# Closing the tail's inverse transform along w on TensorE, with VectorE in place of GpSimd

## What was changed

In the tail, TensorE makes sum and difference itself: for each form and each half of w it adds the products of the even and the odd part in one bank, with the odd matrix negated for the second half, which the host now passes as a third matrix. That is eight 384-column products for a unit, where there were four. ScalarE copies the two sine banks to SBUF, and VectorE combines them with the cosine banks in PSUM (`combine`). GpSimd has no work in the tail. The combining of a unit now precedes the `unfold_h` of the unit before it. ScalarE and VectorE wait for GpSimd's last unit before they enter the tail. The split of the matrices at the start is made in two pieces, since the array has a third matrix.

```diff
-        iw = sb("iw", [128, 2, 2, 128])
+        iw = sb("iw", [128, 2, 3, 128])
...
             def inv_alone(j):
-                for tile in range(4):
-                    inv_tile(j, tile)
+
+                pe.wait_ge(v_in[j.slot], j.uses(1, 2))
+                if j.first >= ALONE + 2:
+                    pe.wait_ge(vp_done, j.count(1, -1))
+                for form in (1, 0):
+                    lone = form == 1 and j.first % GUNITS == 0
+                    for v in range(2):
+                        bank = inv_bank(j, 2 * form + v)
+                        for cols, rows in (((slice(0, GC), 0), (slice(GC, PAIR), 1)) if lone
+                                           else ((slice(0, PAIR), form),)):
+                            for o in range(2):
+                                mm = nc.tensor.matmul(bank[:, cols], iw[:, rows, o + o * v],
+                                                      vmov[:, j.slot, form, o, cols], start=o == 0, stop=o == 1)
+                        mm.then_inc(inv_mm, 1)
...
             def inv_alone(j):
                 if j.first < WUNITS:
-                    for form in range(2):
-                        inv_even(j, form)
+                    if j.first >= ALONE + 2:
+                        act.wait_ge(vp_done, j.count(1, -1))
+                    for v in range(2):
+                        act.wait_ge(inv_mm, j.count(4, v + 1))
+                        nc.scalar.activation(vw_of(j)[1][:, v * PAIR:(v + 1) * PAIR], inv_bank(j, 2 + v)[:, 0:PAIR],
+                                             ACT.Copy).then_inc(vev_done, 1)
                 store_y(act, j - 2)
...
             walk(act, unit)
+            act.wait_ge(vp_done, ALONE)
             walk_w(act, inv_alone, ALONE, ALONE + 4, WUNITS, WUNITS + 2)
...
+            def combine(j):
+
+                dve.wait_ge(yt_rows, j.count(2, 0 if j.first == ALONE else -2))
+                for v in range(2):
+                    dve.wait_ge(vev_done, j.count(2, v + 1))
+                    dve.wait_ge(inv_mm, j.count(4, v + 3))
+                    bank = inv_bank(j, v)[:, 0:PAIR]
+                    c = bank.rearrange("p (r e c) -> p r e c", r=ROWS, e=2)
+                    s = vw_of(j)[1][:, v * PAIR:(v + 1) * PAIR].rearrange("p (r e c) -> p r e c", r=ROWS, e=2)
+                    to = vp_of(j)[:, :, :, v]
...
+                    else:
+                        nc.vector.tensor_tensor(to[:, 0].rearrange("p r e c -> p r (e c)"),
+                                                c.rearrange("p r e c -> p r (e c)"),
+                                                s.rearrange("p r e c -> p r (e c)"), ALU.add)
+                        nc.vector.tensor_tensor(to[:, 1, ::-1, 0], c[:, :, 0], s[:, :, 0], ALU.subtract)
+                        last = nc.vector.tensor_tensor(to[:, 1, ::-1, 1], s[:, :, 1], c[:, :, 1], ALU.subtract)
+                last.then_inc(vp_done, 1)
+
             def inv_alone(j):
-                for tile in range(4):
-                    inv_step(j, tile)
+                if j.first == ALONE:
+                    unfold_h(j - 1)
+                if j.first < WUNITS:
+                    combine(j)
+                if j.first > ALONE:
+                    unfold_h(j - 1)
...
             walk(dve, unit)
+            dve.wait_ge(vp_done, ALONE)
             walk_w(dve, inv_alone, ALONE, ALONE + 2, WUNITS, WUNITS + 1)
...
             walk(pool, unit)
-            walk_w(pool, unfold_p, ALONE, ALONE + 2, WUNITS, WUNITS)
...
+    inv_w = np.concatenate([inv_w, -inv_w[:, :, 1:2]], axis=2)
```

More of the change, by code:

```diff
@@ L548, in inv_tile @@
                 bank = inv_bank(j, tile)
-                alone = j.first >= ALONE
                 split = inv_split(j)
@@ L552, in inv_tile @@
                     pe.wait_ge(v_in[j.slot], j.uses(1, 2))
[L553 to L562, removed]
+                if split:
+                    pe.wait_ge(inv_lo_done, j.count(4, tile + 1 - 4 * INV_SPLIT))
+                if o:
+                    pe.wait_ge(vev_done, j.count(2, form + 1))
+                elif 2 * j.first + form >= 1:
+                    pe.wait_ge(vw_done, j.count(2, form))
                 lone = form == 1 and j.first % GUNITS == 0
@@ L773, in prepare @@
                 dve.wait_ge(wconst_in, 2 * DMA)
[L774 to L778, removed]
+                pairs = [(whole[:, f, 0:2].rearrange("p o s -> p (o s)"), parts[:, :, f].rearrange("p a o s -> p a (o s)"))
+                         for whole, parts in ((fw, fw_parts), (iw, iw_parts)) for f in range(2)]
+                for whole, parts in pairs:
                     prep(nc.vector.tensor_copy(parts[:, 0], whole))
@@ L879, in unfold_w @@
                 if form == 0 and j.first >= 1:
-                    dve.wait_ge(vp_done, j.count(1, 0 if j.first <= ALONE else -1))
+                    dve.wait_ge(vp_done, j.count(1, 0))
                 odd, to = inv_bank(j, 2 * form + 1), vw_of(j)[form]
@@ L927, in fwd_alone @@
                 fold_p(dve, nc.vector, k + 2)
-            def inv_alone(j):
-                for tile in range(4):
-                    inv_step(j, tile)
+            def combine(j):
[7 more added lines that the diff above has]
+                    to = vp_of(j)[:, :, :, v]
+                    if j.first % GUNITS == 0:
+                        nc.vector.tensor_copy(to[:, 0, 0], c[:, 0])
+                        nc.vector.tensor_copy(to[:, 1, 1], s[:, 0])
+                        nc.vector.tensor_tensor(to[:, 0, 1], c[:, 1], s[:, 1], ALU.add)
+                        nc.vector.tensor_tensor(to[:, 1, 0, 0], c[:, 1, 0], s[:, 1, 0], ALU.subtract)
+                        last = nc.vector.tensor_tensor(to[:, 1, 0, 1], s[:, 1, 1], c[:, 1, 1], ALU.subtract)
+                    else:
[5 more added lines that the diff above has]
+                last.then_inc(vp_done, 1)
+            def inv_alone(j):
+                if j.first == ALONE:
[4 more added lines that the diff above has]
+                    unfold_h(j - 1)
             prepare_ones()
@@ L949, in unfold_p @@
                 if j.first >= 1:
-                    pool.wait_ge(yt_rows, j.count(2, 0 if j.first <= ALONE else -2))
+                    pool.wait_ge(yt_rows, j.count(2, 0))
                 source, to = vw_of(j), vp_of(j)
@@ L980, in _ @@
             walk(pool, unit)
-            walk_w(pool, unfold_p, ALONE, ALONE + 2, WUNITS, WUNITS)
-PREPARED = 28
+PREPARED = 30
 def dft_constants():
```

## The program it belongs to

```python
xf = jnp.fft.rfft2(x.astype(jnp.float32), axes=(1, 2), norm='ortho')
xf = xf.reshape(B, H, W // 2 + 1, nb, bs)               # nb 8, bs 96
xs = jnp.stack([xf.real, xf.imag], axis=-1)
sub = xs[:, lo:hi, :kept_modes]                         # all modes
o1 = jax.nn.relu(compl_mul_add_act(sub, w1, b1))
o2 = jnp.zeros_like(xs).at[:, lo:hi, :kept_modes].set(compl_mul_add_act(o1, w2, b2))
o2 = softshrink(o2, 0.01)
xc = (o2[..., 0] + 1j * o2[..., 1]).reshape(B, H, W // 2 + 1, C)
out = jnp.fft.irfft2(xc, s=(H, W), axes=(1, 2), norm='ortho').astype(dtype)
return out + bias                                       # bias is x
```

## Where the time went without the edit

| what | value |
|---|---|
| time, median of 3 | 5832.29 us |
| profiled execution | 5829.62 us, span 5827.8 us |
| TensorE busy | 5692.6 us, 98% of the span |
| VectorE, ScalarE, GpSimd busy | 72%, 53%, 56% |
| tail, 5650 to 5700 us: TensorE / VectorE / ScalarE / GpSimd busy | 30.97 / 27.15 / 7.26 / 26.96 us of 50 |
| the same stretch: granted clock, DMA share | 0.74, 0.85 |

### One profiled run, no edit

How to read it: one execution, slowest core, us unless ns; L and a number is a source line. 1 busy time by engine, 2 the same in 40 slices (tenths; PEclk the granted TensorE clock), 3 DMA queues, 4 the chain that set the end, 5 groups by cost and what they waited for, 6 DMA issues and landing times.

```text
span 5827.8 us, 114234 instructions
## 1 busy us (share of the span) xinstructions
PE 5692.6 (98%) x33586; PEld 4955.0 (85%) x33586; DVE 4196.2 (72%) x6652; ACT 3115.8 (53%) x5913; POOL 3246.1 (56%) x2632
## 2 busy tenths in 40 slices
PE   8999999999999999999999999999999999999975
PEld 4799998888888888888888888888888888999942
DVE  7777767777777777777777777777777776788865
ACT  3566655555555555555555555555555555566621
POOL 4444446666666666666666666666666664222245
PEclk9999999999999999999999999999999999999987
DMA  9755557777777777777777777777777776555577
GB/s 269 231 173 173 169 170 219 220 215 216 216 217 215 227 214 213 225 219 213 222 214 216 216 227 214 214 224 217 213 221 207 224 219 195 170 168 166 170 203 211
DMA packets 1922372, 1215.86 MB, mean 209 GB/s; under 512 B 1131570, under 2 KB 1921570, under 8 KB 1922084
## 3 DMA queue, kind: packets, MB, share of 16 engines
q1 hardware_dynamic: 1850244, 1185.62, 68.6%
q10 hardware_dynamic: 71840, 26.75, 1.7%
HBM read 608.06 MB, written 603.98 MB: 208 GB/s over the span
## 4 chain that ended last, share of the span: by engine, by line
PE 95%; issue 2%; POOL 1%; DVE 1%; DVEq 0%; POOLq 0%; DMA 0%; SPq 0%; ACT 0%; ACTq 0%
PE h_bank L462 15%; PE l_bank L497 12%; PE l_bank L496 12%; PE fwd_bank L541 9%; PE inv_bank L567 9%; PE l_bank L477 8%; PE l_bank L479 6%; PE l_bank L481 6%; PE ih_even L509 5%; PE ih_odd L509 5%; PE l_bank L483 4%; PE h_bank L534 1%; PE inv_bank L571 1%; PE fwd_bank L538 1%; PE fwd_bank L534 1%
## 5 line engine op out<-in xcount | busy, mean ns | idle before, releaser
L744 POOL TENSOR_TENSOR pf<-hf 128x384 f32<-128x384 f32 x856 | 870.7, 1048 | 1304.6 <-DVE wmov L807 1304.6
L653 ACT ACTIVATE above<-l_bank,minus2l 128x384 f32<-128x384 f32 x1032 | 599.8, 581 | 1035.2 <-PE l_bank L497 1035.2
L858 DVE SCALAR_TENSOR_TENSOR shrunk<-l_bank,above 128x384 f32<-128x384 f32 x1032 | 573.4, 556 | 802.3 <-ACT above L653 802.0
L462 PE MATMUL h_bank<-fh,sin 128*96 128x128 f32 x8256 | 1069.8, 272 | 2.7 <-DMA sin<-s_scratch 2.7
L462 PEld LDWEIGHTS h_bank<-fh,sin 128*96 128x96 f32 x8256 | 1010.1, 162 | 4.0 <-issue 3.3
L496 PE MATMUL l_bank<-m,hid 97*128 97x192 f32 x4128 | 1009.3, 325 | 0.3 <-DVE shrunk L858 0.3
L497 PE MATMUL l_bank<-m,hid 96*128 96x192 f32 x4128 | 1007.9, 325 | 0.0
L961 POOL TENSOR_TENSOR vp<-vw 128x768 f32<-128x768 f32 x232 | 434.6, 1873 | 994.1 <-DVE vw L883 994.1
L496 PEld LDWEIGHTS l_bank<-m,hid 97*128 97x128 f32 x4128 | 752.5, 190 | 208.0 <-issue 0.6
L864 DVE TENSOR_TENSOR spec_lo<-h_bank,spec_hi 96x512 fp32r<-96x512 f32 x1032 | 708.5, 687 | 301.2 <-ACT spec_hi L660 297.8
L718 POOL TENSOR_TENSOR hf<-xt 128x384 f32<-128x384 f32 x476 | 827.7, 1739 | 149.8 <-DVE wmov L744 94.5
(11 more groups left out here) (109 smaller groups left out, 9436.0 us busy)
## 6 DMA issues: line engine op xcount, KB each, us to landing
sin<-s_scratch SPq DMA_DIRECT2D x1032, 192.0 KB, 3.5
s_scratch<-wout SPq DMA_DIRECT2D x512, 384.0 KB, 3.4
vmov<-s_scratch SPq DMA_DIRECT2D x512, 384.0 KB, 3.9
s_scratch<-sout SPq DMA_DIRECT2D x1016, 192.0 KB, 2.8
xt<-in_x SPq DMA_DIRECT2D x1008, 192.0 KB, 3.2
out_dram<-yt SPq DMA_DIRECT2D x874, 192.0 KB, 4.2
out_dram<-yt ACTq DMA_DIRECT2D x134, 192.0 KB, 2.4
xt<-in_x SPq DMA_DIRECT2D x32, 96.0 KB, 3.0
```

Of the source, the lines that this page charges most:

```text
L462: mm = nc.tensor.matmul(bank, sin[:, slot, b, tile, e], fh[:, e, matrix], start=True, stop=True)
L744: last = vec.tensor_tensor(to[:, form, :, :, e].rearrange("p v r c -> p r v c"), hf[:, 0, e], hf[:, 1, e, ::-1], alu)
```

## On the chip

Faster: a run takes 0.73% less time than it did.

The changed kernel takes 5790.03 us (median of 4 runs, 5787.87 to 5790.87) against 5832.14 us: 0.9927 of the time before, 95% interval 0.9910 to 0.9944, or 42 us less. The forecast was 5796 us, 5780 to 5820 us.

The account below looks back on a forecast made before the run. It took transfers (5.5 us a unit) to bound the changed tail, TensorE close behind; with slot waits 5.6 to 5.7 us. 32 times 1.15 us saves 37 us, entrance and drain about cancelling: 5796 us, 8 in 10 between 5780 and 5820.

Parts of the forecast that it names:

- a ring through two engines: Tail before: VectorE forms sums and differences, GpSimd joins them, VectorE joins the halves; 6.8 us a unit, about 217 us.
- the opening: Tail: the change takes GpSimd out of the round between the engines and doubles TensorE's products from four to eight.
- The forecast's waits: Kernel before: GpSimd idled 201.6 us for VectorE's odd part, VectorE 47.1 us for GpSimd.
- TensorE's doubled products: Tail after: eight 384-column products a unit, 0.64 us each at full clock, 5.13 us a unit.
- The strongest way to the other side: Tail: gaps keep TensorE at its lower clock, 10.25 us a unit, 5942 us; chance of slower by over 0.2%: 0.06.
- A half-size difference: VectorE in the tail: estimated 0.35 us each, four a unit, within about 4.4 us a unit, below TensorE.
- the mis-sized term: Tail transfers: 1.57 MB a unit at 286 GB/s when full, 5.5 us a unit, becoming the limit.
- the wait for a slot: Tail: loads still wait for the unit two before to leave its slot, so 5.6 to 5.7 us a unit.
- Entrance and drain: Tail's ends: waiting for GpSimd's last unit may cost 2 us; the drain without GpSimd's joining gives about as much back.
- the forecast's tail: The 32 units of the tail: 1.15 us less each, 37 us less in all.

## Review

### Why the prediction was right

**What made the tail slow: right, and it is the main cause.** The forecast said that the tail ran at the pace of a ring through two engines, 6.8 us a unit, and that TensorE waited behind it. The rows of the kernel before show one round (start us, us, engine, line, idle before), merged from the timelines of GpSimd and VectorE:

```profile
5681.22 1.81 POOL L961 TENSOR_TENSOR sout<-above,shrunk 128x768 f32<-128x768 f32 x1 [3.11 <-DVE shrunk L883]
5681.44 0.55 DVE L883 TENSOR_TENSOR vw<-vev,fwd_bank 128x384 f32<-128x384 f32 x1
5682.98 1.00 POOL L962 TENSOR_TENSOR sout<-above,shrunk 128x384 f32<-128x384 f32 x1
5683.94 1.00 POOL L963 TENSOR_TENSOR sout<-shrunk,above 128x384 f32<-128x384 f32 x1
5685.07 1.82 DVE L895 TENSOR_TENSOR yt<-sout 128x768 f32<-128x768 f32 x2 [3.08 <-POOL sout L963]
5686.81 0.55 DVE L882 TENSOR_TENSOR vw<-vev,h_bank 128x384 f32<-128x384 f32 x1
5687.28 0.55 DVE L883 TENSOR_TENSOR vw<-vev,h_bank 128x384 f32<-128x384 f32 x1
5687.98 1.81 POOL L961 TENSOR_TENSOR vp<-vw 128x768 f32<-128x768 f32 x1 [3.04 <-DVE vw L883]
```

GpSimd joins a unit (3.7 us). VectorE waits for that, joins the halves (1.8 us), and only then forms the second part of the next unit (1.0 us), for which GpSimd waits in turn. Opening this ring is the cause of the 42 us. The kernel before, with nothing changed but VectorE's order in the tail, so that it forms both parts of a unit before it joins the halves of the one before, took 5795.4 us: 37 of the 42 us came without one more product on TensorE and without moving any work. In the changed kernel a unit takes 5.42 us in place of 6.78 us; over the 31 steps from the first unit to the last this is 42 us, and the traces show 43.1 us gone from the tail.

**What opens the ring: half seen.** The forecast put the opening down to GpSimd's leaving, and did not name VectorE's order, which closes the ring. Either of the two opens it. With the order alone GpSimd stays, and 37 us are gained; with GpSimd out and VectorE's old order put back the kernel took 5787.1 us, no slower than the change as made.

**The forecast's waits: one of them is mostly not of the tail.** It read from the rows that GpSimd had idled 201.6 us for VectorE and VectorE 47.1 us for GpSimd. Those rows cover the last 428 us, of which the first 200 lie beside the middle, and only one of the two sets of buffers. For the tail alone, from 5606 us on, and with both sets, the waits are alike, 95.7 us on GpSimd and 96.6 us on VectorE, as a ring demands:

```profile
L895 DVE TENSOR_TENSOR yt<-vp 128x768 f32<-128x768 f32 x32 | 29.2, 955 | 49.8 <-POOL vp L963 47.1 <-DMA out_dram<-yt 2.7
L895 DVE TENSOR_TENSOR yt<-sout 128x768 f32<-128x768 f32 x32 | 29.2, 955 | 49.5 <-POOL sout L963 49.5
L961 POOL TENSOR_TENSOR sout<-above,shrunk 128x768 f32<-128x768 f32 x16 | 29.0, 1810 | 50.0 <-DVE shrunk L883 50.0
...
L961 POOL TENSOR_TENSOR vp<-vw 128x768 f32<-128x768 f32 x15 | 27.1, 1809 | 45.7 <-DVE vw L883 45.7
```

**TensorE's doubled products: priced right, but no source of the gain.** The forecast took 0.64 us for a product from the first pass along w, so 5.13 us for eight; with half of the stores' bytes left out, where no load holds TensorE back, it took 5.16 us a unit at its densest. The rise of the granted clock from 0.74 to 1.00 is a companion of the gain, not its cause: with half of the products left out the clock fell to 0.88 and the kernel took 5773.7 us, 16 us less than the change as made.

**The strongest way to the other side did not come.** Gaps were to keep TensorE at its lower clock, at 10.25 us a unit. After the change the gaps are 0.1 to 0.5 us and TensorE is busy 49.4 us of 50. The granted clock was 0.60 in the first five us of the tail (5603 to 5608 us) and 1.00, the upper of the two levels, in the stretches from 5608 to 5750 us.

**VectorE: right.** A half-size difference was put at 0.35 us and measured 344 to 347 ns; a sum 558 ns. The eight instructions of a unit add up to the 4.4 us of the forecast. VectorE's busy time is less, 3.9 us a unit (79.1 us busy in 110 us, at 5.42 us a unit), because instructions that follow one another overlap by some 0.08 us.

**The limit after the change: the mis-sized term.** The forecast scaled the transfers' rate by their share, 249 GB/s at 0.87 to 286 GB/s, and called 5.5 us a unit their limit. In the changed kernel they moved 288 GB/s at a share of 1.02, as if that confirmed it. It did not: with half of the products gone, and every transfer kept, they moved 312 to 317 GB/s and a unit fell to 4.92 us. The row of the first pass from which the forecast took TensorE's price had given a warning, though of other transfers: 305 GB/s at 0.99. Nor is TensorE the limit alone, since with half of the store bytes gone a unit fell to 5.21 us. What the forecast rightly named is the wait for a slot, of which there are two. A slot of the input comes free only when TensorE has finished the unit in it. In the eight refills that lie on the chain that ended last, 5.3 to 5.9 us pass from there to the first product of the next unit in that slot, and that unit takes TensorE 5.16 us. Together this is 10.5 to 11.1 us for two units, so by this estimate 5.2 to 5.5 us for one. A unit came to 5.42 us, not to the 5.6 to 5.7 us of the forecast, which is 6 to 9 us over 32 units.

**Entrance and drain: right in sum.** The entrance was to cost 2 us and the drain to give as much back. On TensorE no wait for GpSimd's last unit shows: it makes the first two units of the tail and goes into the third at 5616.00 us without a gap. The first four products of the tail took 4.81 us, though, at a granted clock of 0.60 and each split in two, where four take 2.58 us later. From the start of the last group of products to the end of the span it is 13 us after the change (5775.80 to 5788.8 us) and was 24 us before (5803.42 to 5827.8 us). That is no gain beside the 43.1 us, which the unit times already explain: before, TensorE ran ahead of VectorE and GpSimd and stood waiting for them.

**What the forecast left out, and some luck.** All that lies in front of the tail came out 4.1 us later in the profiled run. At the start, VectorE's preparation ends 1.2 us later (the first fold behind it begins at 34.66 in place of 33.42 us). Of this, 0.7 us is already there when the splitting of the matrices begins (19.57 in place of 18.84 us), before the inverse matrices, which are now split in two pieces, have their turn. No run shows that this delay reaches the tail. The rest is not settled: in three other kernels with this preparation the tail was entered at 5599.9 to 5602.7 us, against 5599.3 and 5600.8 us in two without it. In the two profiled runs, then, the forecast's tail was 6 us too long (37 us were to go, 43.1 us went) and its front 4.1 us too short; that the time came within 6 us owes something to the two pointing opposite ways.

**Why the change beats the order alone: not separated.** With the order alone GpSimd and VectorE overlap and hinder each other: the joining of the halves takes 1.7 to 1.8 us instead of 0.95 us. A unit takes 5.59 us instead of 5.42 us, which is 5 us over 31 units; the medians are 5 us apart, the tails in the traces 8.7 us (194.1 and 185.4 us). But with the order alone the loads are 35% of the chain from 5612 to 5775 us, and no run tells what the slower joinings cost from what the loads cost. These two kernels were not timed side by side; the changed kernel with VectorE's old order, which was, took 5787.1 us, 8 us less than the order alone.

### What to carry to other kernels

When no engine is full, look for the work that two engines hand to and fro within one round, and ask first whether an order that works one unit ahead opens it: here a changed order on one engine gave 37 of 42 us. When the limit after a change is to be worked out from a transfer rate at a partial share, take that rate as a lower bound, look whether another stretch of the same kernel already moved more (here 305 GB/s, in the first pass along w), and test the limit by leaving out half of each rival's work, one at a time. A full DMA share beside a full TensorE says only that both are near, not which one holds the other.

### What the runs showed of the hardware

GpSimd and VectorE, each joining two SBUF operands at the same time, slow each other. In the kernel before with VectorE's order changed, VectorE's 768-element sum went from 0.95 us alone to 1.7 to 1.8 us, GpSimd's from 1.8 to 2.2 to 2.3 us in the mean and 2.6 us in single ones, while VectorE's 384-element sums with one operand in PSUM kept 542 ns beside the same GpSimd work. The Trainium skill states this in "SBUF — State Buffer", section "Who interferes with whom": a VectorE instruction with two SBUF inputs contends with a GpSimd instruction that reads SBUF; one with at most one SBUF input does not, outside the modes that use two ports; the shared ports are an exclusive lock, and the order of issue decides who blocks. The trace agrees: the pairs take about the sum of their times alone (0.95 and 1.8 us make 2.75 us, and GpSimd's took 2.55 to 2.61 us where VectorE's joining had begun just before).

The share of the DMA engines can pass 1.00 and is no measure of what is left: at 1.02 they moved 288 GB/s in the changed kernel, and at 1.08 they moved 317 GB/s with half of TensorE's products left out, in the same tail with the same transfers.
